# Layer 0's q and k projection as three float32r products from the fourth image on

### What does this kernel compute?

```python
# x: (8, 256, 32, 32); Wq, Wk: (64, 256); Wv, Wu: (256, 256)
xf = x.reshape(B, C, N)                             # N = 1024
v = jnp.einsum('oc,bcn->bno', Wv, xf)
q = jnp.einsum('ic,bcn->bni', Wq, xf)
k = jnp.einsum('ic,bcn->bin', Wk, xf)
relation = jnp.einsum('bni,bim->bnm', q, k) / dist
relation = jax.nn.softmax(relation, axis=-1)
y = jnp.einsum('bnm,bmo->bno', relation, v)
y = y.transpose(0, 2, 1).reshape(B, C, H, W)
u = jnp.einsum('oc,bchw->bohw', Wu, y)
mean = jnp.mean(u, axis=(0, 2, 3), keepdims=True)   # over all images
var = jnp.var(u, axis=(0, 2, 3), keepdims=True)
u_bn = (u - mean) * jax.lax.rsqrt(var + BN_EPS) * bn_gamma + bn_beta
x1 = jax.nn.relu(u_bn + x)
# layer 1: group norm of x1, attention over 1024 tokens with 256 channels,
# projection, and x1 added again
```

### Which lines change?

From the fourth image on (b = 3 to 7) ScalarE copies each 128x512 quarter of x to float32r (the high part), VectorE subtracts it from x (the low part), and TensorE projects q and k with three float32r products in place of each float32 one. The weight is split once, in step 5. A quarter is copied in ScalarE's steps 4 to 7 of the image two before the one it feeds and subtracted one step later, ahead of VectorE's work on the values. The high parts lie in halves of `in_hi` and `in_lo` that layer 0 does not use; for the new buffers the DMA scratch is made smaller. The load of the next x also waits for the subtraction.

```diff
--- before.py
+++ after.py
@@ -88,6 +88,8 @@
             for b in range(1, B) for h in range(2)}
 W0_FOLD = 7
 BY_PE = 2
+SPLIT_FROM = 3
+X_SPLIT = {(b, i): NT * (b - 2) + 4 + i for b in range(SPLIT_FROM, B) for i in range(2 * KC)}
 VALUES_AT = {0: 4, 1: 5} | {n: n + A_LAG for n in range(BY_PE, TILES)}
 HI_AT = {2: 4} | {n: n + H_LAG for n in range(3, TILES)}
 
@@ -130,6 +132,7 @@
         x_raw = sb("x_raw", [P, 2, KC, HALF])
         in_hi = sb("in_hi", [P, KC, N], F32R)
         in_lo = sb("in_lo", [P, KC, N], F32R)
+        x_lo = sb("x_lo", [P, 2, KC, HALF], F32R)
 
 
         qs = sb("qs", [P, 2, N], F32R)
@@ -151,6 +154,8 @@
         u = sb("u", [P, KC, N])
 
         wqk_raw = sb("wqk_raw", [P, KC, P])
+        wqk_hi = sb("wqk_hi", [P, KC, P], F32R)
+        wqk_lo = sb("wqk_lo", [P, KC, P], F32R)
         w0_whole = sb("w0_whole", [P, KC, C])
         w0_hi = sb("w0_hi", [P, KC, C], F32R)
         w0_lo = sb("w0_lo", [P, KC, C], F32R)
@@ -191,6 +196,7 @@
         gn_shift = sb("gn_shift", [P, 2, KC])
 
 
+        x_hi = [spare[:, 1, :].rearrange("p (k n) -> p k n", k=KC) for spare in (in_hi, in_lo)]
         u_flat = u[:, :, :].rearrange("p k n -> p (k n)")
         wv_raw, wu_t = (u_flat[:, i * KC * C:(i + 1) * KC * C].rearrange("p (k c) -> p k c", c=C)
                         for i in range(2))
@@ -241,6 +247,8 @@
         res_done, relu_done, gn_added, gn_agg, gn_pe, gn_sq, gn_var, gn_step = (
             sem(s) for s in ("res_done", "relu_done", "gn_added", "gn_agg", "gn_pe", "gn_sq",
                              "gn_var", "gn_step"))
+        wqk_hi_done, wqk_lo_done, x_hi_done, x_lo_done = (
+            sem(s) for s in ("wqk_hi_done", "wqk_lo_done", "x_hi_done", "x_lo_done"))
         h_done, h_hi_done, h_lo_done = sem("h_done"), sem("h_hi_done"), sem("h_lo_done")
         proj1, proj1_hi, proj1_lo = sem("proj1"), sem("proj1_hi"), sem("proj1_lo")
         ut_done, turned, added, stored = (sem(s) for s in ("ut_done", "turned", "added", "stored"))
@@ -359,6 +367,8 @@
             def load_x(b, h):
 
                 sp.wait_ge(qk_proj, 2 * (b - 1) + h + 1)
+                if b > SPLIT_FROM:
+                    sp.wait_ge(x_lo_done, 2 * KC * (b - 1 - SPLIT_FROM) + KC * (h + 1))
                 sp.dma_start(x_raw[:, h, :, :].rearrange("p k n -> p (k n)"), x[b, h])\
                     .then_inc(x_loaded[h], 16)
 
@@ -422,6 +432,14 @@
                     pe.wait_ge(q_lo_done, 2 * b + h - 1)
                 if (b, h) == (2, 1):
                     pe.wait_ge(fold_dve, 1)
+                if b >= SPLIT_FROM:
+                    pe.wait_ge(wqk_lo_done, 1)
+                    for k in range(KC):
+                        pe.wait_ge(x_lo_done, 2 * KC * (b - SPLIT_FROM) + KC * h + k + 1)
+                        last = mm3(m_ps[:, h, :], wqk_hi[:, k, :], wqk_lo[:, k, :], x_hi[h][:, k, :],
+                                   x_lo[:, h, k, :], k == 0, k == KC - 1)
+                    last.then_inc(qk_proj, 1)
+                    return
                 if b > 0:
                     pe.wait_ge(x_loaded[h], 16 * b)
                 for k in range(KC):
@@ -783,6 +801,17 @@
                     copy(by_quadrants(pt_hi, layer, n, part), by_chunks(layer, n, part))\
                         .then_inc(pt_hi_done[layer], 1)
 
+            def split_wqk():
+
+                copy(wqk_hi[:, :, :], wqk_raw[:, :, :]).then_inc(wqk_hi_done, 1)
+
+            def split_x(b, i):
+                h, k = divmod(i, KC)
+                act.wait_ge(x_loaded[h], 16 * b)
+                if b > SPLIT_FROM:
+                    act.wait_ge(qk_proj, 2 * (b - 1) + h + 1)
+                copy(x_hi[h][:, k, :], x_raw[:, h, k, :]).then_inc(x_hi_done, 1)
+
             def take_first_hi(n):
 
                 for h in range(2):
@@ -860,6 +889,11 @@
                     take_q(b, h)
                 for b, pair in at_step(V_SPLIT, g):
                     split_v(b, pair)
+                if g == W0_FOLD - 2:
+                    act.wait_ge(wqk_loaded, 16)
+                    split_wqk()
+                for b, i in at_step(X_SPLIT, g):
+                    split_x(b, i)
                 if g == 2:
                     move_late_quadrants(0, BY_PE)
                 for i in at_step(Z_TAKEN_ACT, g):
@@ -1048,6 +1082,13 @@
                 less_hi(kt[INTER:P, 2 * (b % 2) + 1, half(h)], m_ps[INTER:P, h, :],
                         kt[INTER:P, 2 * (b % 2), half(h)]).then_inc(k_lo_done, 1)
 
+            def split_x_lo(b, i):
+                h, k = divmod(i, KC)
+                dve.wait_ge(x_hi_done, 2 * KC * (b - SPLIT_FROM) + i + 1)
+                if b > SPLIT_FROM:
+                    dve.wait_ge(qk_proj, 2 * (b - 1) + h + 1)
+                less_hi(x_lo[:, h, k, :], x_raw[:, h, k, :], x_hi[h][:, k, :]).then_inc(x_lo_done, 1)
+
             def take_q_lo(b, h):
                 dve.wait_ge(q_hi_done, 2 * b + h + 1)
                 less_hi(qs[INTER:P, b % 2, half(h)], m_ps[0:INTER, h, :],
@@ -1137,11 +1178,16 @@
                     turn_blocks(0, g - 1)
                 if g == W0_FOLD + 1:
                     split_fold(0)
+                if g == W0_FOLD - 2:
+                    dve.wait_ge(wqk_hi_done, 1)
+                    less_hi(wqk_lo[:, :, :], wqk_raw[:, :, :], wqk_hi[:, :, :]).then_inc(wqk_lo_done, 1)
                 for b in at_step(GRAM_ADDED, g):
                     add_gram(b)
                 for b, h in at_step(QK_LO_TAKEN, g):
                     take_k_lo(b, h)
                     take_q_lo(b, h)
+                for b, i in at_step(X_SPLIT, g - 1):
+                    split_x_lo(b, i)
                 for i in at_step(Z_TAKEN_DVE, g):
                     dve.wait_ge(z_turns, i + 1)
                     nc.vector.tensor_copy(
@@ -1404,7 +1450,8 @@
     arrays = [dict(shared, x_dram=np.ascontiguousarray(halves[order]),
                    x_tok_dram=np.concatenate([tokens[order[:1]], in_runs[order[1:]]]))
               for order in orders]
-    nc = bacc.Bacc("TRN2", target_bir_lowering=False, num_devices=CORES)
+    nc = bacc.Bacc("TRN2", target_bir_lowering=False, num_devices=CORES,
+                   dynamic_dma_scratch_size=4096)
     args = [nc.dram_tensor(name, arrays[0][name].shape, F32, kind="ExternalInput").ap()
             for name in ("x_dram", "x_tok_dram", "wqk_t_dram", "wu0_t_dram", "wv0_dram",
                          "qkv_w_dram", "wp_t_dram", "params_dram", "consts_dram")]
```

### What did one profiled run look like?

How to read it: one execution, slowest core, us unless ns; L and a number is a source line. 1 busy time by engine, 2 the same in 40 slices (tenths; PEclk the granted TensorE clock), 3 DMA queues, 4 the chain that set the end, 5 groups by cost and what they waited for, 6 DMA issues and landing times.

```text
span 403.1 us, 7114 instructions; the slowest of 8 cores (400.0 to 403.1 us)
## 1 busy us (share of the span) xinstructions
PE 390.3 (97%) x2564; PEld 348.8 (87%) x2564; DVE 311.6 (77%) x607; ACT 243.8 (60%) x392; POOL 242.1 (60%) x141
## 2 busy tenths in 40 slices
PE   8788999999999999999999999999998999999996
PEld 7467889989997998899899979999988987888996
DVE  1579999798887988797888869788855468687853
ACT  2584785777577676757775766677554225335651
POOL 0363899897788869678968878599546010012430
PEclk9899999999999999999999999999999999999999
DMA  7838759748856975796498656746654000034542
GB/s 187 296 91 212 217 135 288 213 108 243 234 136 133 264 203 132 171 231 189 106 251 235 141 123 151 203 110 147 151 164 106 0 2 2 1 70 94 125 114 69
DMA packets 48978, 60.96 MB, mean 151 GB/s; under 512 B 5424, under 2 KB 43824, under 8 KB 48560
## 3 DMA queue, kind: packets, MB, share of 16 engines
q1 hardware_dynamic: 48368, 59.99, 58.4%
q10 hardware_dynamic: 576, 0.52, 0.4%
HBM read 19.60 MB, written 1.05 MB: 51 GB/s over the span
## 4 chain that ended last, share of the span: by engine, by line
PE 68%; DVE 14%; DMA 7%; ACT 4%; issue 4%; SPq 3%; POOL 0%; DVEq 0%; ACTq 0%
PE a_ps L410 37%; PE s_ps L410 15%; PE m_ps L410 14%; DMA pt<-turned 4%; DVE turned L1010 4%; DVE pexp L983 3%; DMA tok<-x_tok_dram 3%; SPq L310 2%; DVE neg_max L1264 1%; ACT pexp L813 1%; PE s_ps L563 1%; DVE z_sum L1043 1%; ACT pt_hi L762 1%; ACT pexp L891 1%; DVE kt L949 1%
## 5 line engine op out<-in xcount | busy, mean ns | idle before, releaser
L1329 POOL TENSOR_TENSOR pt_lo<-pt,pt_hi 128x1024 fp32r<-128x1024 f32 (+2 forms) x48 | 110.0, 2292 | 79.0 <-ACT pt_hi L762 78.9
L410 PE MATMUL a_ps<-v,pt_hi 128*128 128x256 f32 x752 | 137.4, 283 | 2.1 <-DVE z_sum L1043 1.2
L410 PEld LDWEIGHTS a_ps<-v,pt_hi 128*128 128x128 f32 x752 | 119.0, 191 | 6.3 <-issue 1.9
L410 PE MATMUL a_ps<-v,pt_lo 128*128 128x256 f32 x376 | 106.1, 282 | 0.0
L813 ACT ACTIVATE pexp<-pexp,neg_max 128x1024 f32<-128x1024 f32 x64 | 73.6, 1150 | 52.0 <-DVE neg_max L988 50.7
L1010 DVE STREAM_TRANSPOSE turned<-pexp 128x1024 f32<-128x1024 f32 x69 | 96.4, 1397 | 4.1 <-ACT pexp L891 3.8
L983 DVE CUSTOM_DVE_ANT_0 pexp<-s_ps,fixed 128x1024 f32<-128x1024 f32 x63 | 76.5, 1215 | 10.1 <-PE s_ps L410 10.0
L410 PE MATMUL s_ps<-kt,qs 128*128 128x512 f32 x256 | 76.9, 422 | 3.7 <-DVE pt_lo L949 1.3
L410 PEld LDWEIGHTS a_ps<-v,pt_lo 128*128 128x128 f32 x376 | 71.7, 191 | 0.0
L762 ACT ACTIVATE pt_hi<-pt 128x1024 fp32r<-128x1024 f32 (+4 forms) x55 | 51.3, 944 | 28.9 <-DMA pt<-turned 28.7
L1329 POOL TENSOR_TENSOR in_lo<-pt,in_hi 128x1024 fp32r<-128x1024 f32 x21 | 50.5, 2406 | 26.4 <-ACT in_hi L762 26.4
(11 more groups left out here) (145 smaller groups left out, 488.9 us busy)
## 6 DMA issues: line engine op xcount, KB each, us to landing
pt<-turned SPq DMA_DIRECT2D x272, 128.0 KB, 2.7
tok<-x_tok_dram SPq DMA_DIRECT2D x16, 512.0 KB, 6.4
x_raw<-x_dram SPq DMA_DIRECT2D x14, 512.0 KB, 5.3
kt<-kt SPq DMA_DIRECT2D x6, 512.0 KB, 5.6
x_raw<-x_dram SPq DMA_DIRECT2D x4, 256.0 KB, 6.1
tok<-qkv_w_dram SPq DMA_DIRECT2D x1, 768.0 KB, 8.2
out_dram<-u SPq DMA_DIRECT2D x3, 256.0 KB, 2.2
fixed<-consts_dram SPq DMA_DIRECT2D x1, 576.0 KB, 12.4
```

What stands on the lines that cost most here:

```text
L410: return nc.tensor.matmul(o, a, b, start=start, stop=stop)
L1329: nc.gpsimd.tensor_tensor(by_quadrants(pt_lo, layer, n, part), by_chunks(layer, n, part), by_quadrants(pt_hi, layer, n, part).bitcast(F32) ...
```

### How long did it take before?

| | |
|---|---|
| time, median of 3 runs | 404.46 us |
| the profiled execution's own time | 404.89 us |
| span of its slowest core | 403.1 us |
| cores | 400.0 to 403.1 us, granted clock 0.989 to 1.000 |
| PE busy | 390.3 us (97%) |
| DVE busy | 311.6 us (77%) |
| ACT busy | 243.8 us (60%) |
| POOL busy | 242.1 us (60%) |
| 170 to 210 us, within layer 0: PE, DVE, ACT, POOL busy of 40 us | 40.00, 33.82, 27.43, 30.37 us |
| chain that ended last | PE 68%, DVE 14%, DMA 7%, ACT 4% |
| ScalarE copy of 128x512 to float32r (v<-tok) | 620 ns |

### Did it help?

Run time went up by 2.2%.

The changed kernel took 416.32 us (median of 4 runs: 410.32, 416.06, 416.58 and 417.46) against 404.53 us before; the ratio is 1.0215, with a 95% interval of 1.0171 to 1.026. Slower, where faster was forecast. With all cores at 0.995 or more the change took 410.32 us, 5.8 us over the kernel before. It also took 416.58 us so, with two cores at 414.8 and 412.1 us; no other run shows this, and its cause stays open.

The account below looks back on a forecast made before the run. The prediction took TensorE to bound the kernel in the middle of layer 0: 404.46 - 3.2 (shorter projections) + 0.3 (weight's split, occasional waits) = 401.6 us, 8 times in 10 between 400.6 and 403.8 us.

Parts of the forecast that it names:

- TensorE's price: Layer 0, half an image's projection on TensorE: six float32r products cost 1.40 us instead of 1.72 us, 0.32 us less.
- the price of the subtraction: Layer 0, VectorE: each of 20 subtractions takes 0.69 us, 13.8 us in all, 2.8 us per image of some 37 us.
- That still fits, with little over: Layer 0, VectorE: its waits for ScalarE's part of z and for scores take in the added subtractions.
- the wait for z: VectorE waits 15.0 us for ScalarE's z over about four and a third images; three of an image's four subtractions fill it.
- the wait for scores: VectorE waits roughly 1.9 us per image for scores; the fourth subtraction and TensorE running 0.64 us sooner eat 1.3 us.
- The place ahead of the work on z: In VectorE's steps of layer 0, subtractions just ahead of z work should mostly fill the wait for ScalarE's z.
- The gain itself: Layer 0, TensorE: ten half-image projections, each 0.32 us shorter, shorten the run by 3.2 us.
- TensorE's saving: TensorE's projections in layer 0: 0.32 us less per half image, so TensorE runs 0.64 us sooner per image.
- The other side: Layer 0: VectorE and ScalarE fall behind, scores buffer frees late, TensorE waits; 6.9 us added, 408.2 us; slower by over 0.3%: 0.08.

### Why was the prediction wrong?

The main cause: VectorE's subtraction of x and its high part has two operands in SBUF and is held up until GpSimd's instruction ends. Of 160 subtractions on eight cores 150 began while a GpSimd instruction ran, and all of these ended 0.53 to 0.58 us after its end. A subtraction took 1.48 us on average (2.85 us at most) where 0.69 us had been reckoned, and VectorE, not TensorE, came to set the pace of layer 0. With 16 of the 20 subtractions replaced by a one-operand block transpose at the same place, each 0.69 us, the kernel took 403.28 us against 404.46 us before the change, with every core at 0.985 or more of TensorE's clock. With the subtractions it took 410.32 and 409.60 us in two such runs, beside 403.91 to 405.38 us of the kernel before. The 416.32 us is the median of its first four runs, two of which had cores at 0.92 to 0.93.

- **TensorE's price was right.** The forecast for half an image was 1.40 us for six float32r products in place of 1.72 us for the float32 ones; the trace has 1.40 us.
- **The step that failed is the price of the subtraction.** The forecast took 0.69 us, 13.8 us for 20, from the same instruction in layer 1. There GpSimd does next to nothing (3.84 us of the 40 us from 330 us on); in layer 0 it is busy for 30 to 32 us of 40, and the 20 took 29.6 us per core on average. On core 5, at full clock, the shortest of the 20 took 1.06 us, and the added work came to 18.3 us between 130 and 290 us where 12 x 0.69 = 8.3 us was reckoned. VectorE's busy time rose by 27.7 us on the slowest core, not 13.8. The Trainium skill, page "SBUF — State Buffer", section "Who interferes with whom", has the rule for two SBUF inputs against GpSimd's reads; by that rule the price of layer 1 could not be carried over, and the traces here agree (1.48 us against 0.69 on average).
- **The sign stood in the trace of the kernel before.** In layer 1 VectorE and GpSimd share a subtraction of the turned probabilities, both operands in SBUF. VectorE's part of 384 columns takes 0.55 us, but 1.69 us where it began 0.30 us into GpSimd's instruction, and it ended 0.41 us after that. Where VectorE's came first, GpSimd's took 1.81 us and not 1.58.

```profile
360.08 1.58 POOL L1329 TENSOR_TENSOR pt_lo<-pt,pt_hi 128x640 fp32r<-128x640 f32 x1 [23.23 <-ACT pt_hi L762]
360.38 1.69 DVE L1024 TENSOR_TENSOR pt_lo<-pt,pt_hi 128x384 fp32r<-128x384 f32 x1
...
372.24 0.55 DVE L1024 TENSOR_TENSOR pt_lo<-pt,pt_hi 128x384 fp32r<-128x384 f32 x1
372.41 1.81 POOL L1329 TENSOR_TENSOR pt_lo<-pt,pt_hi 128x640 fp32r<-128x640 f32 x1 [4.65 <-ACT pt_hi L762]
```

- **"That still fits, with little over" was right for the size reckoned and only for it.** The forecast held that VectorE's waits would take in the added work. The one-operand stand-in at 0.69 us cost nothing measurable (403.28 us, against 403.39 us with the 16 subtractions left out). But on core 5, from 130 to 290 us, it did so less by filling the wait for z, as the forecast had it (2.4 us less), than by using up the wait for scores (4.0 us less, to 0.6 us). The subtraction brought 10 us more of hold-up in that stretch, and most of that had nowhere to go.
- **The place ahead of the work on z was rightly seen as the cheap one.** Moved behind it, most subtractions escaped the hold-up (medians 0.68 and 0.72 us on core 5, mean 0.87 us on all) and the kernel still took 408.27 us.
- **The gain itself was put too high.** With 16 of the 20 subtractions left out, the mean span of the cores at full clock fell by 1.2 us (401.0 to 399.8), not 3.2 us. TensorE's saving itself came out: on core 5 of the profiled run 2.5 us of the 2.6 us forecast from image 3's projection to image 7's. But image 3's own four subtractions stay in that kernel, and the stretch in which they run, up to image 3's projection, took 32.7 us against 31.8 before on the mean of eight cores. So about 0.9 us of the missing 2.0 us is found there; that these subtractions cause it is likely, but no run left out all 20, and the rest is open. ScalarE's copies are not in it: with 16 of 20 left out too the mean span was 400.1 us.
- **The other side had been seen with the wrong cause.** The prediction gave 408.2 us if half of 13.8 us of subtraction reached the path, and 8% to any slowing. That the time at full clock (410.32 and 409.60 us) lies near it is luck: the subtraction was twice as long, while work of the length reckoned was taken in.

The shorter stream of TensorE bought nothing in the end: with the float32 products kept and all the splitting added, the mean span of the cores at full clock was 405.9 us, the same as with the float32r products.

### What carries over to other kernels?

A duration read where the other engines rest is no price for a busy stage. Before work with two operands in SBUF is put on VectorE, look at what GpSimd does at that moment; if it works on SBUF for most of the stage, reckon with a hold-up to the end of its instruction. An operand in PSUM, or an instruction with one operand, kept its length here. In the trace of the kernel before, look at the longest instance of such an instruction, not at the shortest: it shows what a hold-up costs. The hold-up is inside the instruction, so the idle time does not show it. And when TensorE is the only full engine but the next one has some 15% to spare, as here, a gain on TensorE of under 1% is soon paid back: add up the second engine's step, not its share.

### What was not expected of the hardware?

- The hold-up works both ways: GpSimd's 128x512 instruction behind a subtraction took 1.75 us where it takes 1.29 us otherwise, and the two that a subtraction overtook by 0.01 and 0.02 us of their start took 2.94 and 2.92 us in place of 2.41.
- VectorE's subtractions with one operand in PSUM were not held up: the 16 of k's low part (64x512) took 0.69 us each in layer 0 (694 to 696 ns), before and after the change, with GpSimd as busy.
- The size of the hold-up depends on the moment: subtractions ran from 0.67 to 2.85 us, and cores that run the same program at full clock spread from 401.7 to 408.3 us in one run of the changed kernel, against 399.9 to 404.3 us in the most spread one of the kernel before.
- The granted clock of a pair of cores was 0.81 from about 20 to 170 us in the first profile of the change, with TensorE busy throughout (149.7 of 150 us on core 7). The kernel before shows pairs of cores with a low clock in other runs too; what starts it stays open.
